# The residual store of a mixer and mixture-of-experts block: beta added by GpSimd instead of a pre-filled output

## The chip, the core and the metric

The kernel runs on one core of a Trainium2 chip. The metric is the device time of one execution, in microseconds. Before the change it was 831.39 us, the median of three runs (831.0, 831.39 and 835.28).

## The reference, cut to what matters

`x` has 8 samples of 512 tokens of 256 numbers. A small matrix product of `c` gives each sample six rows of 256 (shift, scale and gate of each half). The first half is a mixer, the second a router with the two best of 8 experts and a LayerNorm with `gamma` and `beta`.

```python
h = _layernorm(x) * (1 + ca) + sa
x = x + ga * _L0_attn_ref(h, ...)          # x1 in the kernel
h = _layernorm(x) * (1 + cb) + sb          # the router's rows
x = x + gb * _L0_ffn_ref(h, ...)           # ends with layer_norm(tgt + tgt2, gamma, beta)
```

So the output is `x1 + gb*beta + gb*gamma*norm(...)`. The middle term is one row of 256 for each sample, the same for its 512 tokens. It is called the beta row here.

## The kernel before, in words

One block is one sample: 512 tokens, as `SUB` = 4 tiles of 128 tokens. The mixer is a software pipeline over iterations `i` = 0 to 7 (`STAGES`, the list that every engine's `run` follows). Iteration `i` does the front of block `i` (projections, convolution, `fc`), the middle of block `i-1` (`out_proj`, `o_tile`, `x1`), and the routing of block `i-2` (`h2` rows, logits, ranks, scatter). Iterations 3 to 5 are a hardware loop, the others are written out. What follows the last iteration (middle of block 7, routing of 6 and 7) is called the transition here. Then come the experts over tiles of 256 tokens, and the final LayerNorm.

Each engine runs its own program in order, and semaphores tie them together. The places that matter are these.

- **SP** issues most transfers on one queue. At the start it stores the modulation rows to HBM (`modd`) and reads back `ga_row` (the gate) and `rt_row` (scale and shift of the router's input), each spread over 128 partitions. In iteration `i` it first fills block `i` of the output with the beta row, from HBM to HBM (L375). In iterations 1 to 5 it then loads the input of block `i+2` into `xa` (L382), once `xn_done` says that ScalarE has normalised the block before it (L672). The reload of `xr` and `ga_row` (L378, L379) waits until the previous block's `x1` is done.
- **DVE** in iteration `i` runs `o_tile(i-1, 0)`, `o_tile(i-1, 1)`, then `ln1_stats(i+2)` on `xa` (L924, L927), then `o_tile(i-1, 2)`. `o_tile` (L1054) writes `tmp` = PSUM x `ga_row`, and frees the PSUM bank that TensorE's `proj_gate(i, 2)` waits for (`t_done`). The Newton steps of the reciprocal square root (L962 to L973) end the iteration. TensorE's `spread_rstd` (L1551) of the next iteration waits for them.
- **GpSimd** (POOL) adds `x1 = tmp + xr` (`x1_add`, L524). Its iteration with routing is: `add_x1(i-2)`, one accumulating transfer of `x1` onto the filled output (L552), then `h2_rows(i-2)` (L564, L567, two operations for each tile), `x1_add(i-1)`, `payload` and the eight indirect transfers of `scatter(i-2)` (L544). After the last iteration come `add_x1(6)` and `h2_rows(6)`, for which TensorE's `turn_h2(6)` (L1595) waits.
- At the start POOL also waits for the zero rows of `moe_acc` (`acc_filled`, L370) and issues two indirect accumulates (L593) ahead of the first `x1_add`.
- The last block's `x1` stays in SBUF: `keep_x1_last` adds the beta row to it during the experts, from `rt_row`.

`xa`, `xr` and `xn` are parts of one buffer, so a transfer into any of them reads `front_pool<-in_x` in the profile. `x1` reads `x`, and `xn2` reads `xn`.

Of the kernel before, what the change touches and what calls it, by code (L numbers as in the profile page):

```python
# [28 lines left out]
ALU = mybir.AluOpType  # L29
# [3 lines left out]
P = 128  # L33
# [9 lines left out]
def adaln_kernel(nc, x, in_wT, convT, conv_b, ln_g, ln_b, fcT, fc_b, cproj, cproj_b, outT,  # L43
# [25 lines left out]
    with ExitStack() as ctx:  # L69
# [99 lines left out]
        ga_row = sb("ga_row", [P, D])  # L169
        rt_row = sb("rt_row", [P, 2, D])  # L170
# [70 lines left out]
        xn2_done rt_loaded h2_step h2_last_step beta_stored x1_stored row_done row_stored h2T_ps h2T_hi h2T_lo  # L241
# [30 lines left out]

        def block_rows(t, b):
            return t[b * SEQ:(b + 1) * SEQ, :] if isinstance(b, int) else t[bass.ds(b * SEQ, SEQ), :]

        def beta_row(b):
            src = modd[b:b + 1, 3:4, :] if isinstance(b, int) else modd[bass.ds(b, 1), 3:4, :]
            return src.rearrange("a r d -> a (r d)").partition_broadcast(SEQ)
# [58 lines left out]
        def _(sp):  # L337
# [29 lines left out]
            sp.dma_start(ga_row[:, :], mod_bc(0, 0, 1)).then_inc(S["ga_loaded"], 16)  # L367
            sp.dma_start(rt_row[:, :, :].rearrange("p r d -> p (r d)"), mod_bc(0, 1, 3)).then_inc(S["rt_loaded"], 16)
# [4 lines left out]
            def body(i, front, mid, route, pre, pre2):  # L373
                if front:
                    sp.dma_start(block_rows(out_rows, i), beta_row(i)).then_inc(S["beta_stored"], 16)  # L375
                if mid and not (isinstance(i, int) and i == 1):
                    sp.wait_ge(S["x1_done"], (i - 1) * SUB)
                    sp.dma_start(xr[:, :, :], rows_of(x_rows, i - 1)).then_inc(S["xr_loaded"], 16)  # L378
                    sp.dma_start(ga_row[:, :], mod_bc(i - 1, 0, 1)).then_inc(S["ga_loaded"], 16)  # L379
                if pre2 and not (isinstance(i, int) and i == 0):  # L380
                    sp.wait_ge(S["xn_done"], i + 2)
                    sp.dma_start(xa[:, :, :], rows_of(x_rows, i + 2)).then_inc(S["xa_loaded"], 16)  # L382
                if route:
                    b = i - 2
                    sp.wait_ge(S["row_done"], b * SUB + SUB)
                    sp.dma_start(rows_of(moe_acc, b), h2x[:, :, 0:D]).then_inc(S["row_stored"], 16)
                    sp.dma_start(rt_row[:, :, :].rearrange("p r d -> p (r d)"),
                                 mod_bc(b + 1, 1, 3)).then_inc(S["rt_loaded"], 16)
                if isinstance(i, int) and i == 2:

                    sp.wait_ge(S["w_lo"], 6)
                    load_w(sp, 0)
# [4 lines left out]
            sp.dma_start(ga_row[:, :], mod_bc(NB - 1, 0, 1)).then_inc(S["ga_loaded"], 16)  # L397
            sp.wait_ge(S["row_done"], (NB - 1) * SUB)
# [5 lines left out]

            sp.dma_start(rt_row[:, 0, :], mod_bc(NB - 1, 3, 4)).then_inc(S["rt_loaded"], 16)
# [59 lines left out]
        def _(pool):  # L465
# [50 lines left out]
            def x1_add(b, j):  # L516
                pool.wait_ge(S["t_done"], b * SUB + j + 1)
                if j == 0:
                    pool.wait_ge(S["xr_loaded"], (b + 1) * 16)
                    if not (isinstance(b, int) and b == 0):  # L520

                        pool.wait_ge(S["xn2_done"], b * SUB)
                        wait_alone(pool, S["x1_stored"], b * 16)
                pool.tensor_tensor(x1[:, j, :], tmp[:, j, :], xr[:, j, :], ALU.add).then_inc(S["x1_done"], 1)  # L524
# [23 lines left out]
            def add_x1(b):  # L548

                wait_alone(pool, S["x1_done"], (b + 1) * SUB)  # L550
                wait_alone(pool, S["beta_stored"], (b + 1) * 16)
                pool.dma_start(rows_of(out_rows, b), x1[:, :, :], accum_op=ALU.add).then_inc(S["x1_stored"], 16)  # L552

            def keep_x1_last():

                wait_alone(pool, S["rt_loaded"], (NB + 1) * 16)
                for j in range(SUB):
                    pool.tensor_tensor(x1[:, j, :], x1[:, j, :], rt_row[:, 0, :], ALU.add).then_inc(S["x1b_done"], 1)
# [11 lines left out]
            def body(i, front, mid, route, pre, pre2):  # L570
                if route:
                    b = i - 2
                    add_x1(b)
                    if not (isinstance(b, int) and b == 0):

                        pool.wait_ge(S["row_stored"], b * 16)
                        pool.wait_ge(S["scattered"], b * (32 * SUB))
                    h2_rows(b, h2x)
                if mid:
                    for j in range(SUB):  # L580
                        x1_add(i - 1, j)
                if route:
                    payload(i - 2, h2x)
                    scatter(i - 2, h2x)

# [11 lines left out]
            add_x1(NB - 2)  # L597
# [65 lines left out]
        def _(act):  # L663
# [246 lines left out]
            act.wait_ge(S["beta_stored"], NB * 16)  # L910
# [8 lines left out]
        def _(dve):  # L919
# [126 lines left out]
            def o_tile(b, j):  # L1046

                if j == 0:
                    dve.wait_ge(S["ga_loaded"], (b + 1) * 16)
                    if not (isinstance(b, int) and b == 0):  # L1050
                        dve.wait_ge(S["x1_done"], b * SUB)
# [62 lines left out]
            def x1_last(b, j):  # L1114
                if j == 0:
                    dve.wait_ge(S["xr_loaded"], (b + 1) * 16)
                    dve.wait_ge(S["xn2_done"], b * SUB)
                    dve.wait_ge(S["x1_stored"], b * 16)
# [733 lines left out]
```

## Time and profile before

| | |
|---|---|
| median of three runs | 831.39 us |
| the profiled execution | 832.78 us, its span 831.1 us |
| TensorE (PE) matmul busy | 708.2 us, 85% of the span |
| DVE, ACT, POOL busy | 537.1, 351.0, 401.8 us |
| granted TensorE clock, mean | 0.929 of 2.4 GHz |
| fills of the output (L375) | 8 of 512 KB, 10.9 us each to landing |
| stores of `x1` (L552) | 7 of 512 KB, 5.8 us each to landing |

Spans are counted from the first instruction. The profiled execution was 1.68 us longer than its span, and 1.39 us above the median. A busy share is an average over stages that wait for different things, so the rows further down are taken stage by stage: what an engine waited for is in brackets behind its instruction.

### The profile page before, as it was taken

The numbers are of one execution on the slowest core, as the hardware profiler recorded it, in microseconds if no ns is written. First come the engines' busy times: TensorE is split into PE (matmuls) and PEld (weight loads), VectorE is DVE, ScalarE is ACT, GpSimd is POOL, SyncE is SP. The second block draws the span as 40 slices with busy tenths as digits, with TensorE's granted clock in tenths as the row PEclk, the third lists the DMA queues.
The fourth block names the chain that finished last, engine by engine and source line by source line (L and its number), as shares of the span: only waits on it lengthen the run. The fifth ranks groups of instructions, "written<-read, shape, count | busy, mean of one in ns | idle before, by whom it ended". The sixth has DMA issues, their size and how long they took to land.

```text
span 831.1 us, 18388 instructions
## 1 busy us (share of the span) xinstructions
PE 708.2 (85%) x6366; PEld 546.0 (66%) x6366; DVE 537.1 (65%) x1273; ACT 351.0 (42%) x694; POOL 401.8 (48%) x489
## 2 busy tenths in 40 slices
PE   4996999999998995505998999999999999999800
PEld 3464565665656563404987899988899998889700
DVE  6883676868676777752758755557855555755557
ACT  4541646454545535122435333334533333433335
POOL 1253146455454547440555555555555555555523
PEclk9998999999999998756999999999999999999955
DMA  8214274544553424664535532325333333323478
GB/s 282 102 43 130 35 197 104 150 102 116 107 118 68 107 72 132 232 200 131 138 76 134 152 51 46 49 46 139 53 51 51 51 51 47 50 45 50 89 241 176
DMA packets 77595, 87.55 MB, mean 105 GB/s; under 512 B 16216, under 2 KB 68328, under 8 KB 77424
## 3 DMA queue, kind: packets, MB, share of 16 engines
q1 hardware_dynamic: 48672, 46.58, 19.8%
q0 software_dynamic: 18288, 25.18, 18.0%
q10 hardware_dynamic: 10592, 15.25, 5.4%
q8 instruction: 23, 0.38, 0.2%
q14 instruction: 20, 0.16, 0.1%
HBM read 54.11 MB, written 37.07 MB: 110 GB/s over the span
## 4 chain that ended last, share of the span: by engine, by line
PE 54%; DVE 14%; issue 9%; DMA 8%; ACT 7%; POOL 5%; DVEq 0%; POOLq 0%; SPq 0%; ACTq 0%
PE bank L292 16%; PE bank L293 16%; PE bank L294 16%; DMA moe_sum<-y_w,idcur 3%; DMA front_pool<-in_x 2%; DVE r_sb L1026 2%; PE bank L1766 2%; POOL x L524 1%; ACT xn L728 1%; PE bank L1509 1%; DVE sq L953 1%; DMA xm<-expert_lists 1%; POOL expert_lists L544 1%; POOL h2x L564 1%; ACT front_pool L672 1%
## 5 line engine op out<-in xcount | busy, mean ns | idle before, releaser
L882 ACT ACTIVATE r_sb<-bank,b1c 128x256 f32<-128x256 f32 x288 | 119.7, 473 | 239.1 <-PE bank L294 233.8
L638 POOL DMA_INDIRECT moe_sum<-y_w,idcur x72 | 118.0, 1639 | 168.0 <-DVE y_w L1400 147.0
L292 PE MATMUL bank<-xmT,weight_pool 128*128 128x256 f16 x400 | 110.2, 276 | 1.6 <-DVE xmT L1372 1.6
L293 PE MATMUL bank<-xmT,weight_pool 128*128 128x256 f16 x400 | 110.1, 275 | 0.0
L294 PE MATMUL bank<-xmT,weight_pool 128*128 128x256 f16 x400 | 110.1, 275 | 0.0
L292 PE MATMUL bank<-weight_pool,rT 128*128 128x256 f16 x400 | 109.1, 273 | 0.5 <-DVE rT L1389 0.5
L293 PE MATMUL bank<-weight_pool,rT 128*128 128x256 f16 x400 | 109.0, 273 | 0.0
L294 PE MATMUL bank<-weight_pool,rT 128*128 128x256 f16 x400 | 109.0, 273 | 0.0
L1389 DVE TENSOR_TENSOR rT<-r_sb,rT 128x512 f16<-128x512 f32 x144 | 100.8, 700 | 5.0
L1387 DVE CAST rT<-r_sb 128x512 f16<-128x512 f32 x144 | 65.3, 453 | 58.5 <-ACT r_sb L882 55.3
L1400 DVE SCALAR_TENSOR_TENSOR y_w<-bank,wcur,b2w 128x256 f32<-128x256 f32 x72 | 31.4, 477 | 94.0 <-PE bank L294 86.2
L544 POOL DMA_INDIRECT expert_lists<-h2x,slot_u x56 | 57.9, 1034 | 25.8 <-issue 15.2
L292 PE MATMUL bank<-xT,mixer_w 128*128 128x512 f16 x128 | 50.2, 392 | 10.5 <-DVE tmp L1054 7.6
L292 PE MATMUL bank<-front_pool,rT 128*128 128x256 f16 x176 | 48.0, 273 | 3.2 <-DVE rT L1389 3.2
L293 PE MATMUL bank<-xT,mixer_w 128*128 128x512 f16 x128 | 49.9, 390 | 0.0
L294 PE MATMUL bank<-xT,mixer_w 128*128 128x512 f16 x128 | 49.6, 388 | 0.0
L292 PE MATMUL bank<-xmT,front_pool 128*128 128x256 f16 x176 | 48.0, 273 | 0.3 <-issue 0.3
L524 POOL TENSOR_TENSOR x<-tmp,front_pool 128x256 f32<-128x256 f32 x28 | 20.6, 741 | 56.8 <-DVE tmp L1054 56.8
L293 PE MATMUL bank<-front_pool,rT 128*128 128x256 f16 x176 | 48.0, 273 | 0.0
L294 PE MATMUL bank<-front_pool,rT 128*128 128x256 f16 x176 | 48.0, 273 | 0.0
L293 PE MATMUL bank<-xmT,front_pool 128*128 128x256 f16 x176 | 48.0, 273 | 0.0
L294 PE MATMUL bank<-xmT,front_pool 128*128 128x256 f16 x176 | 48.0, 273 | 0.0
(262 smaller groups left out, 1779.7 us busy)
## 6 DMA issues: line engine op xcount, KB each, us to landing
xm<-expert_lists SPq DMA_DIRECT2D x37, 256.0 KB, 3.0
front_pool<-in_x SPq DMA_DIRECT2D x16, 512.0 KB, 3.9
out_x<-modulation_rows SPq DMA_DIRECT2D x8, 512.0 KB, 10.9
mixer_w<-in_W1T ACTq DMA_DIRECT2D x4, 1024.0 KB, 5.3
mixer_w<-in_W2T ACTq DMA_DIRECT2D x4, 1024.0 KB, 9.4
out_x<-x POOLq DMA_DIRECT2D x7, 512.0 KB, 5.8
moe_sum<-h2x SPq DMA_DIRECT2D x7, 512.0 KB, 4.4
weight_pool<-in_W1T ACTq DMA_DIRECT2D x3, 1024.0 KB, 5.0
```

Source lines behind the costliest of these rows:

```text
L292: pe.matmul(ps, sh, mh, start=first, stop=False)
L293: pe.matmul(ps, sh, ml, start=False, stop=False)
L294: return pe.matmul(ps, sl, mh, start=False, stop=last)
L524: pool.tensor_tensor(x1[:, j, :], tmp[:, j, :], xr[:, j, :], ALU.add).then_inc(S["x1_done"], 1)
L544: pool.indirect_dma_start(out=gathered, out_offset=bass.IndirectOffsetOnAxis(ap=slot_u[:, k, j:j + 1], axis=0), in_=rows[:, j, :], in_offs ...
L638: pool.indirect_dma_start(out=moe_acc, out_offset=bass.IndirectOffsetOnAxis(ap=idcur[:, j:j + 1], axis=0), in_=y_w[:, j, :], in_offset=Non ...
L882: act.activation(hf[:, c, :], bank[c // 2][:, (c % 2) * T:(c % 2 + 1) * T], ACT.Relu, bias=b1c[:, e * KF + c:e * KF + c + 1], scale=1 / WS)\
L1026: dve.scalar_tensor_tensor(out=r_sb[:, c, :], in0=bank[4 + c][:, :], scalar=cb16[:, c:c + 1], in1=gate_sb[:, c, :], op0=ALU.add, op1=ALU.m ...
L1387: dve.tensor_copy(hm[:, 0, 2 * q:2 * q + 2, :], pair).then_inc(S["hm_hi"], 1)
L1389: dve.tensor_tensor(hm[:, 1, 2 * q:2 * q + 2, :], pair, hm[:, 0, 2 * q:2 * q + 2, :], ALU.subtract).then_inc(S["hm_lo"], 1)
L1400: dve.scalar_tensor_tensor(out=y_w[:, j, :], in0=bank[4 + j][:, 0:D], scalar=wcur[:, j:j + 1], in1=b2w[:, j, :], op0=ALU.mult, op1=ALU.add ...
L1766: mm = pe.transpose(bank[6][:, o:o + P], xm[:, j, k * P:(k + 1) * P], ident[:, :])
```

## The change

The output is no longer filled. A new buffer `be_row` takes the beta row over 128 partitions. GpSimd adds it to `x1` tile by tile, writes the sum into `tmp` (which `x1_add` has just read), and stores `tmp` with a plain transfer, still from GpSimd's own queue. The call is now at the end of an iteration for block `i-1`, where it was at the start of the next one; behind the last iteration it has gone. SP loads `be_row` behind `ga_row`, for all but the first block after a wait for the four additions (`xb_done`). DVE's first `o_tile` of a block now waits until the store has read `tmp`, and GpSimd's first `x1_add` no longer waits for a store. `keep_x1_last` takes `be_row`.

```diff
@@ SP
             sp.dma_start(ga_row[:, :], mod_bc(0, 0, 1)).then_inc(S["ga_loaded"], 16)
+            sp.dma_start(be_row[:, :], mod_bc(0, 3, 4)).then_inc(S["be_loaded"], 16)
             sp.dma_start(rt_row[:, :, :].rearrange("p r d -> p (r d)"), mod_bc(0, 1, 3)).then_inc(S["rt_loaded"], 16)
...
             def body(i, front, mid, route, pre, pre2):
-                if front:
-                    sp.dma_start(block_rows(out_rows, i), beta_row(i)).then_inc(S["beta_stored"], 16)
                 if mid and not (isinstance(i, int) and i == 1):
                     sp.wait_ge(S["x1_done"], (i - 1) * SUB)
                     sp.dma_start(xr[:, :, :], rows_of(x_rows, i - 1)).then_inc(S["xr_loaded"], 16)
                     sp.dma_start(ga_row[:, :], mod_bc(i - 1, 0, 1)).then_inc(S["ga_loaded"], 16)
+                    sp.wait_ge(S["xb_done"], (i - 1) * SUB)
+                    sp.dma_start(be_row[:, :], mod_bc(i - 1, 3, 4)).then_inc(S["be_loaded"], 16)
...
             sp.dma_start(ga_row[:, :], mod_bc(NB - 1, 0, 1)).then_inc(S["ga_loaded"], 16)
+            sp.wait_ge(S["xb_done"], (NB - 1) * SUB)
+            sp.dma_start(be_row[:, :], mod_bc(NB - 1, 3, 4)).then_inc(S["be_loaded"], 16)
...
-            sp.dma_start(rt_row[:, 0, :], mod_bc(NB - 1, 3, 4)).then_inc(S["rt_loaded"], 16)
@@ GpSimd
                     if not (isinstance(b, int) and b == 0):
-                        pool.wait_ge(S["xn2_done"], b * SUB)
-                        wait_alone(pool, S["x1_stored"], b * 16)
+                        wait_alone(pool, S["xn2_done"], b * SUB)
...
-            def add_x1(b):
-                wait_alone(pool, S["x1_done"], (b + 1) * SUB)
-                wait_alone(pool, S["beta_stored"], (b + 1) * 16)
-                pool.dma_start(rows_of(out_rows, b), x1[:, :, :], accum_op=ALU.add).then_inc(S["x1_stored"], 16)
+            def store_x1(b):
+                wait_alone(pool, S["be_loaded"], (b + 1) * 16)
+                wait_alone(pool, S["x1_done"], (b + 1) * SUB)
+                for j in range(SUB):
+                    pool.tensor_tensor(tmp[:, j, :], x1[:, j, :], be_row[:, :], ALU.add).then_inc(S["xb_done"], 1)
+                wait_alone(pool, S["xb_done"], (b + 1) * SUB)
+                pool.dma_start(rows_of(out_rows, b), tmp[:, :, :]).then_inc(S["x1_stored"], 16)
...
                 if route:
                     b = i - 2
-                    add_x1(b)
...
                     scatter(i - 2, h2x)
+                if mid:
+                    store_x1(i - 1)
...
             run(pool, body)
-            add_x1(NB - 2)
             h2_rows(NB - 2, h2x_last)
@@ ScalarE
-            act.wait_ge(S["beta_stored"], NB * 16)
@@ DVE, o_tile
                     dve.wait_ge(S["ga_loaded"], (b + 1) * 16)
                     if not (isinstance(b, int) and b == 0):
-                        dve.wait_ge(S["x1_done"], b * SUB)
+                        dve.wait_ge(S["x1_stored"], b * 16)
@@ DVE, x1_last
-                    dve.wait_ge(S["x1_stored"], b * 16)
+                    dve.wait_ge(S["xb_done"], b * SUB)
```

SP, from the first read-back of the modulation rows to the load of block 3's input. Before (`out_x<-modulation_rows` is the fill):

```order
L367 DMA ga_row<-modulation_rows 128x256
L368 DMA rt_row<-modulation_rows 128x512
L370 DMA moe_sum<-filler 256x1x256
L375 DMA out_x<-modulation_rows 512x256 x2
L382 DMA front_pool<-in_x 128x4x256
L375 DMA out_x<-modulation_rows 512x256
```

and now:

```order
L361 DMA ga_row<-modulation_rows 128x256
L362 DMA be_row<-modulation_rows 128x256
L363 DMA rt_row<-modulation_rows 128x512
L365 DMA moe_sum<-filler 256x1x256
L377 DMA front_pool<-in_x 128x4x256
```

Two fills stood between the zero rows and the load of `xa`, and one behind it. Now nothing of the queue stands there, and the load of `be_row` is ahead of `rt_row`.

GpSimd, from the end of the last iteration to the first rows of block 6 (`expert_lists` is the scatter, `h2x<-` and `front_pool<-` are `h2_rows`). Before:

```order
L538 TENSOR_SCALAR ids<-ids 128x4
L544 DMA expert_lists<-h2x,slot_u 34816x264 x8
L552 DMA out_x<-x 128x4x256
L564 TENSOR_TENSOR front_pool<-xn,rt_row 128x256
L567 TENSOR_TENSOR front_pool<-front_pool,rt_row 128x256
```

and now:

```order
L532 TENSOR_SCALAR ids<-ids 128x4
L538 DMA expert_lists<-h2x,slot_u 34816x264 x8
L547 TENSOR_TENSOR tmp<-x,be_row 128x256 x4
L549 DMA out_x<-tmp 128x4x256
L561 TENSOR_TENSOR front_pool<-xn,rt_row 128x256
L564 TENSOR_TENSOR front_pool<-front_pool,rt_row 128x256
```

The store is in the same place between scatter and `h2_rows`, with four additions ahead of it. The same holds at the end of each iteration before.

## Rows read from the trace of the kernel before

**Rows 1.** Stretches: busy time of each engine (instructions), granted clock, DMA share, GB/s.

```profile
core 0: us, PE busy (x) PEld busy (x) DVE busy (x) ACT busy (x) POOL busy (x), PEclk, DMA share, GB/s
41.00:62.00 21.00, 20.10 (x139) 13.07 (x138) 17.94 (x48) 9.88 (x17) 10.62 (x10) 1.00 0.15 43
62.00:83.00 21.00, 13.40 (x97) 9.14 (x96) 6.71 (x23) 4.15 (x9) 7.90 (x7) 0.84 0.49 128
...
136.00:173.00 37.00, 36.11 (x339) 22.37 (x338) 26.78 (x79) 19.41 (x37) 19.27 (x26) 0.95 0.45 112
```

**Rows 2.** Chain of work that ended last, 60 to 80 us: start, us, what.

```profile
64.62 11.86 DMA front_pool<-in_x
...
78.43 0.32 DVE tmp L1054
```

**Rows 3.** SP's timeline, 57 to 66 us: start, us, queue, line, operation.

```profile
57.97 1.40 SPq L375 DMA_DIRECT2D out_x<-modulation_rows  x2
64.62 0.39 SPq L382 DMA_DIRECT2D front_pool<-in_x  x1
```

**Rows 4.** DVE's timeline at the same place; in brackets the idle time before and what ended it.

```profile
76.50 1.41 DVE L924 BATCH_NORM_STATS2 bn<-front_pool 128x6 f32<-128x256 f32 x4 [8.66 <-DMA front_pool<-in_x]
```

**Rows 5.** TensorE's timeline around its stall.

```profile
70.92 0.27 PE L294 MATMUL bank<-comp_w,sT 128*128 128x256 f16 x1
78.79 0.61 PE L292 MATMUL bank<-xT,mixer_w 128*128 128x512 f16 x1 [7.60 <-DVE tmp L1054]
...
82.01 0.38 PE L294 MATMUL bank<-xT,mixer_w 128*128 128x512 f16 x1
82.22 0.38 PE L292 MATMUL bank<-xT,mixer_w 128*128 128x512 f16 x1
```

**Rows 6.** Transfers issued from 58 to 60 us: issues, KB each, median us to landing.

```profile
out_x<-modulation_rows SPq DMA_DIRECT2D x2, 512.0 KB, 11.7
```

**Rows 7.** The same input load issued at 80.25, 107.73 and 119.47 us (three stretches).

```profile
front_pool<-in_x SPq DMA_DIRECT2D x1, 512.0 KB, 3.6
...
front_pool<-in_x SPq DMA_DIRECT2D x1, 512.0 KB, 4.6
...
front_pool<-in_x SPq DMA_DIRECT2D x1, 512.0 KB, 9.6
```

**Rows 8.** GpSimd's timeline behind the last scatter of an iteration, 169 to 176 us.

```profile
169.37 1.44 POOL L552 DMA_DIRECT2D out_x<-x  x1
175.74 0.73 POOL L564 TENSOR_TENSOR h2x<-xn,rt_row 128x256 f32<-128x256 f32 x1 [4.92 <-ACT xn L728]
```

**Rows 9.** DVE's timeline in the same iteration and the next, then TensorE's.

```profile
171.27 0.17 DVE L971 SCALAR_TENSOR_TENSOR rstd<-newton 128x12 f32<-128x12 f32 x1
...
181.74 0.42 DVE L1054 TENSOR_TENSOR tmp<-bank,ga_row 128x256 f32<-128x256 f32 x1 [0.66 <-PE bank L294]
...
173.84 0.60 PE L1551 MATMUL bank<-ident,rstd 128*128 128x128 f32 x4
```

**Rows 10.** GpSimd's timeline: two additions back to back, then the transition.

```profile
78.81 1.41 POOL L524 TENSOR_TENSOR x<-tmp,front_pool 128x256 f32<-128x256 f32 x2 [10.51 <-DVE tmp L1054]
...
322.00 1.45 POOL L552 DMA_DIRECT2D out_x<-x  x1
322.89 1.32 POOL L564 TENSOR_TENSOR front_pool<-xn,rt_row 128x256 f32<-128x256 f32 x1
...
328.77 1.05 POOL L567 TENSOR_TENSOR front_pool<-front_pool,rt_row 128x256 f32<-128x256 f32 x1
```

**Rows 11.** TensorE's timeline at the transition, then DVE's.

```profile
329.88 1.97 PE L1595 MATMUL bank<-ident,front_pool 128*128 128x128 f32 x8 [4.93 <-POOL front_pool L567]
...
323.66 0.58 DVE L971 SCALAR_TENSOR_TENSOR rstd<-newton 128x4 f32<-128x4 f32 x1
...
335.37 0.43 DVE L1054 TENSOR_TENSOR tmp<-bank,ga_row 128x256 f32<-128x256 f32 x1 [2.17 <-PE bank L294]
```

**Rows 12.** Transfers by line: issues, KB each, median us to landing (two lines).

```profile
out_x<-x POOLq DMA_DIRECT2D x7, 512.0 KB, 5.8
...
moe_sum<-front_pool SPq DMA_DIRECT2D x1, 512.0 KB, 12.2
```

More of the change, by code:

```diff
@@ L169, in adaln_kernel @@
         ga_row = sb("ga_row", [P, D])
+        be_row = sb("be_row", [P, D])
         rt_row = sb("rt_row", [P, 2, D])
@@ L240, in adaln_kernel @@
         u_ps u_scaled s_f32 s_hi s_lo o_ps t_done xr_loaded ga_loaded x1_done
-        xn2_done rt_loaded h2_step h2_last_step beta_stored x1_stored row_done row_stored h2T_ps h2T_hi h2T_lo
+        xn2_done rt_loaded h2_step h2_last_step be_loaded xb_done x1_stored row_done row_stored h2T_ps h2T_hi h2T_lo
         router_hi router_lo         lg_ps mask_step mask_done weights_done rank_ps slot_step slots_done fill_rows_ready
@@ L271, in mod_bc @@
             return src.rearrange("a r d -> a (r d)").partition_broadcast(P)
[L273 to L278, printed above, removed]
         def col(t, b):
@@ L546, in scatter @@
                             in_=rows[:, j, :], in_offset=None).then_inc(S["scattered"], 16)
-            def add_x1(b):
+            def store_x1(b):
+                wait_alone(pool, S["be_loaded"], (b + 1) * 16)
                 wait_alone(pool, S["x1_done"], (b + 1) * SUB)
-                wait_alone(pool, S["beta_stored"], (b + 1) * 16)
-                pool.dma_start(rows_of(out_rows, b), x1[:, :, :], accum_op=ALU.add).then_inc(S["x1_stored"], 16)
+                for j in range(SUB):
+                    pool.tensor_tensor(tmp[:, j, :], x1[:, j, :], be_row[:, :], ALU.add).then_inc(S["xb_done"], 1)
+                wait_alone(pool, S["xb_done"], (b + 1) * SUB)
+                pool.dma_start(rows_of(out_rows, b), tmp[:, :, :]).then_inc(S["x1_stored"], 16)
             def keep_x1_last():
-                wait_alone(pool, S["rt_loaded"], (NB + 1) * 16)
+                wait_alone(pool, S["be_loaded"], NB * 16)
                 for j in range(SUB):
-                    pool.tensor_tensor(x1[:, j, :], x1[:, j, :], rt_row[:, 0, :], ALU.add).then_inc(S["x1b_done"], 1)
+                    pool.tensor_tensor(x1[:, j, :], x1[:, j, :], be_row[:, :], ALU.add).then_inc(S["x1b_done"], 1)
             def h2_rows(b, rows):
```

## The prediction

> **What bounds the kernel now.** I read the stretches first, then the chain of waits, then the timelines where the change touches an engine. A steady iteration of the mixer has TensorE busy for 36.11 of 37.00 us [rows 1], so work on other engines costs nothing there as long as it keeps inside its gaps. The first stretch with middle work, 62 to 83 us, has 13.40 of 21.00 and a mean clock of 0.84 [rows 1]. The chain says why: the load of block 3's input is issued at 64.62 and lands 11.86 us later, and only then do its statistics and the third `o_tile` run, at 78.43 [rows 2]. DVE is idle for 8.66 us on that load [rows 4], and TensorE, done with `out_proj` at 70.92 + 0.27 = 71.19, starts `proj_gate` at 78.79, 7.60 us later [rows 5]. SP had issued two fills at 57.97 [rows 3], which take 11.7 us to landing in the median [rows 6], on the queue in which the load then follows. The same load takes 3.6 and 4.6 us in quieter places, and 9.6 us behind 2 MB of weights [rows 7]. The second place is the transition. There GpSimd goes from the last scatter to the store at 322.00 and straight on to `h2_rows` at 322.89, whose last step (328.77 + 1.05) releases TensorE after 4.93 us of idleness [rows 10, 11].
>
> **The change, part by part.**
>
> *The fills go, first at the start.* In front of the `xa` load there are then `ga_row`, `be_row`, `rt_row` and the zero rows; of what is left, GpSimd's two accumulates run beside it. I take the landing as 4.6 us, the slower of the quiet rows, because of these accumulates; 3.6 and 9.6 are the ends [rows 7]. So it lands at 64.62 + 4.6 = 69.2 instead of 76.5. From DVE's start on the statistics to TensorE's start it was 78.79 - 76.50 = 2.29 us [rows 4, 5], so the third `o_tile` would release TensorE at 71.5, with TensorE free at 71.19. Gain: 78.79 - 71.5 = **7.3 us** (7.6 with a landing of 3.6 us, when TensorE itself is the limit; 2.3 with 9.6 us).
>
> *The clock.* After the stall the first eight matmuls of 512 columns took 82.01 - 78.79 = 3.22 us, against 0.21 us each afterwards [rows 5], which is the 1.2 GHz level against 2.4 GHz. At full clock they take 8 x 0.21 = 1.7 us. With a stall of some 0.3 us in place of 7.6 I expect no fall. Gain: **1.5 us** (0 if it falls anyway).
>
> *The other fills* land where nothing waits: in steady iterations the loads come back long before use, and TensorE is busy. Counted as 0. The cover is that TensorE's work is the longest there, not that transfers are short.
>
> *`be_row` at the start* puts one more issue (about 0.4 us) and 128 KB ahead of the zero rows, for which GpSimd waits before its first `x1_add`. That addition may be up to 1 us later. DVE needs it before the statistics on `xa`, which still wait for the landing at 69.2. Cost 0 (up to 0.3 us if the load lands at 68.2).
>
> *Four additions for each block on GpSimd.* Two back to back take 1.41 us [rows 10], so four take 2.8 us, and with the wait for the last of them 2.9 us. In a steady iteration they start where the store did, at 169.37. From there the store held GpSimd for 322.89 - 322.00 = 0.89 us, and `h2_rows` waited for ScalarE until 175.74 [rows 8, 10]. After: 169.37 + 2.9 + 0.89 = 173.2, still 2.5 us early. Cost 0; without the gap it would be 2.9 us an iteration.
>
> *The store is 2.9 us later, and DVE waits for it.* Issued at 172.3, with 5.8 us to landing as the accumulating one had [rows 12], it is through at 178.1; the next block's first `o_tile` is at 181.74 [rows 9]. 3.6 us to spare. Behind that wait all of DVE's program is queued, and TensorE's `proj_gate` behind it, so this matters below. At the transition the store goes at 324.9, and even with the 12.2 us that a store took beside the weight loads [rows 12] it lands at 337.1. `o_tile(7, 0)`, at 335.37 [rows 11], will be 2.9 us later, at 338.3. Cost 0.
>
> *SP waits for `xb_done`* between `ga_row` and `be_row`. In a steady iteration that lasts to 172.3; the queue's next issue waits for ScalarE until after 180 anyway, and `be_row` itself is wanted a whole iteration later. Cost 0. The `rt_row` load of the beta row at the end goes, worth nothing: nobody waits for it.
>
> *The transition.* Here the additions have no gap: the chain goes scatter, store, `h2_rows`, `turn_h2(6)`. It is 2.9 us later, and everything behind it (top-2, scatter of block 7, first expert tile) hangs on that chain. Cost: **2.9 us**, ends 2.0 (if the plain store's issue is cheaper than 0.89) and 3.6 (if GpSimd's operations stretch beside DVE's, as the first of `h2_rows` did, 1.32 us against 0.73 [rows 8, 10]).
>
> *GpSimd's additions beside DVE's Newton steps.* At 323.66 a Newton step of 0.17 us took 0.58 us beside GpSimd's `h2_rows` [rows 9, 11], so 0.4 us for one step. The additions now begin at 169.37, and the steps end at 171.27 + 0.17 = 171.44, against TensorE's need at 173.84 [rows 9]: 2.4 us to spare, the tightest of the iterations. Six steps slowed by 0.4 us fit exactly. Cost 0 (up to 0.4 us). The Trainium skill, SBUF — State Buffer, section on the two separate sides, is stricter: a DVE operation with two SBUF inputs and a GpSimd one that reads SBUF lock each other out for a whole instruction. By that rule DVE could lose the whole length of the additions, 2.8 us against the 2.4, and the sum would be 0.4 us worse for that iteration. The trace agrees that there is such a slowing, with 0.58 us against 0.17.
>
> *Sum:* -7.3 - 1.5 + 2.9 = -5.9 us. Against the profiled execution, 832.78 - 5.9 = 826.9; that execution was 1.39 us above the median of 831.39, so I predict **825.5 us**. What a measurement of this kernel can tell from no change is about 0.5%, 4.2 us.
>
> **The rivals.**
>
> *A. The clock falls elsewhere.* A steady iteration has a mean clock of 0.95 with TensorE almost always busy [rows 1]: it runs at the 1.2 GHz level for about a tenth of 37 us, which costs half of that, 1.8 us. The iteration of the stall has no second such piece. With the stall gone the fall may come later in the same iteration. For it: all steady iterations show it. Against: the stretch of 41 to 62 us, which ends the first iteration without such a stall, has a clock of 1.00 [rows 1]. Then -5.9 + 1.8 = -4.1, **827.3 us**.
>
> *B. The load was late for other reasons* (the accumulates, the broadcast rows). Landing in 9.6 us [rows 7], gain 2.3 us, and a stall of some 5 us may keep the fall of the clock: -2.3 + 2.9 = +0.6, **832.0 us**, no change to be seen. Against: nothing but 256 KB of accumulates is left beside it, and the 9.6 us had 2 MB ahead.
>
> *C. The store becomes the wait: slower.* The first `o_tile` of a block needs the store's landing, and the store is issued only after scatter and additions. It decides once landing exceeds 181.74 - 172.3 = 9.4 us. With 12.2 us [rows 12] the price is 2.8 us in each of five iterations (blocks 2 to 6), 14 us: 825.5 + 14 = **839.5 us**. For: it is on the queue of eight scatters. Against: so was the accumulating store, which landed in 5.8 us in the median of seven, and a plain store has less to do.
>
> *D. The fills do not go*, or the order differs: the order of SP's queue excludes that.
>
> **How the numbers follow.** Forecast 0.62, A 0.2, B 0.1, C 0.08. The forecast's own ends are 831.39 - 7.6 - 1.5 + 2.0 = 824.3 and 831.39 - 7.3 - 1.5 + 0.4 + 3.6 = 826.6; A's upper end is 1.8 us above that, 828.4. With 0.6 to 0.8 us on either side for what two medians differ by, the range is **823.5 to 829.0**. It leaves out B and C, 0.18 together. Faster by over 0.5% (below 827.2): the forecast and half of A, 0.72. Within 0.5%: the rest of A and nearly all of B, 0.19. Slower: C and a little of B, 0.09.
>
> **What would show it.** Right: the `xa` load lands within 5 us, DVE's idle time on it is about 1 us in place of 8.66, TensorE's 7.60 us gap is under 1 us, and the clock of 62 to 83 us is near 1. Then four additions of 0.7 us before each store, still some 2 us of idle time before the steady `h2_rows`, and a gap before `turn_h2(6)` of about 7.8 us in place of 4.93. Wrong: DVE idle before a first `o_tile` on `out_x<-tmp`, or `h2_rows` starting with no idle time in steady iterations, or a span of the experts that differs.

## The result, and the profile after

The changed kernel took 828.41 us in the median of 8 runs (827.28 to 831.38), the kernel before 831.91 us in 8 runs beside it (830.88 to 835.28). The ratio is 0.9962, with a 95% interval of 0.9943 to 0.998: 0.4% faster, where the forecast of 825.5 us stood for 0.7%. The same kernel was timed again with the second set of experiments: 829.7 us in 12 runs, ratio 0.9953 [0.9934, 0.9972]. The profiled execution took 830.12 us.

The page of the profile after:

```profile
span 828.4 us, 18409 instructions
...
PE 703.1 (85%) x6366; PEld 545.0 (66%) x6366; DVE 548.4 (66%) x1273; ACT 351.8 (42%) x694; POOL 416.7 (50%) x517
...
PEclk9999999999999996757999999999999999999955
```

Against the table before, DVE is busy for 11 us more and POOL for 15 us more. The POOL part is the 28 additions less the cheaper store issues. DVE has as many instructions as before (1273) and no new work, so some of them take longer.

**At the start the change did what it should.** The load is issued at the same time as before [rows 3], and lands so (the issues of DMA in 62 to 66 us, KB and us to landing in the last columns):

```profile
front_pool<-in_x SPq DMA_DIRECT2D x1, 512.0 KB, 3.9
```

DVE's timeline from there on (start, duration, line, operation, and the idle time before it with its releaser):

```profile
68.70 1.41 DVE L920 BATCH_NORM_STATS2 bn<-front_pool 128x6 f32<-128x256 f32 x4 [0.70 <-DMA front_pool<-in_x]
70.25 0.38 DVE L923 BATCH_NORM_AGGREGATE mean_var<-bn 128x2 f32<-128x6 f32 x4
70.55 0.39 DVE L1050 TENSOR_TENSOR tmp<-bank,ga_row 128x256 f32<-128x256 f32 x1
```

TensorE's timeline, the last `out_proj` work and the first `proj_gate`:

```profile
71.09 0.27 PE L288 MATMUL bank<-comp_w,sT 128*128 128x256 f16 x1
71.19 0.38 PE L286 MATMUL bank<-xT,mixer_w 128*128 128x512 f16 x1
```

The same stretch by windows (length, busy time of PE, PEld, DVE, ACT and POOL, granted clock, share and GB/s of DMA):

```profile
62.00:83.00 21.00, 21.00 (x221) 13.98 (x220) 13.19 (x33) 9.97 (x19) 10.34 (x11) 1.00 0.38 102
```

The load lands after 3.9 us where it took 11.86 [rows 2]. DVE's idle time on it is 0.70 us in place of 8.66 [rows 4], TensorE's gap of 7.60 us [rows 5] has gone, and TensorE is busy in all 21.00 us at a clock of 1.00, where it was 13.40 us at 0.84 [rows 1].

**In the steady iterations something new stands.** DVE's timeline of the Newton steps that end iteration 3:

```profile
159.56 0.17 DVE L960 TENSOR_SCALAR newton<-newton 128x12 int32<-128x12 int32 x1
159.76 0.17 DVE L963 SCALAR_TENSOR_TENSOR newton<-newton 128x12 f32<-128x12 f32 x1
159.97 0.77 DVE L965 TENSOR_TENSOR newton<-newton 128x12 f32<-128x12 f32 x1
160.77 0.65 DVE L967 SCALAR_TENSOR_TENSOR newton<-newton 128x12 f32<-128x12 f32 x1
161.45 0.64 DVE L963 SCALAR_TENSOR_TENSOR newton<-newton 128x12 f32<-128x12 f32 x1
162.12 0.65 DVE L965 TENSOR_TENSOR newton<-newton 128x12 f32<-128x12 f32 x1
162.80 0.60 DVE L967 SCALAR_TENSOR_TENSOR newton<-newton 128x12 f32<-128x12 f32 x1
163.43 0.17 DVE L963 SCALAR_TENSOR_TENSOR newton<-newton 128x12 f32<-128x12 f32 x1
```

POOL beside it, with the additions, the store, and the first step of `h2_rows`:

```profile
160.60 2.77 POOL L547 TENSOR_TENSOR tmp<-x,be_row 128x256 f32<-128x256 f32 x4
164.17 0.83 POOL L549 DMA_DIRECT2D out_x<-tmp  x1 [0.81 <-POOL tmp L547]
166.08 0.72 POOL L561 TENSOR_TENSOR h2x<-xn,rt_row 128x256 f32<-128x256 f32 x1 [1.08 <-ACT xn L725]
```

And PE, which needs `rstd`:

```profile
164.14 0.65 PE L1547 MATMUL bank<-ident,rstd 128*128 128x128 f32 x4 [1.31 <-DVE rstd L967]
```

Five steps of 0.17 us each take 0.60 to 0.77 us, so the chain is 3.31 - 5 x 0.17 = 2.46 us longer, and TensorE waits for it for 1.31 us. GpSimd itself still has 1.08 us to spare before `h2_rows`, and the store of `tmp`, with 3.6 us to landing, holds nobody up.

**At the transition** POOL's timeline answers to [rows 10], PE's and DVE's to [rows 11]:

```profile
314.45 2.75 POOL L547 TENSOR_TENSOR tmp<-x,be_row 128x256 f32<-128x256 f32 x4
317.82 0.82 POOL L549 DMA_DIRECT2D out_x<-tmp  x1 [0.62 <-POOL tmp L547]
318.67 0.75 POOL L561 TENSOR_TENSOR front_pool<-xn,rt_row 128x256 f32<-128x256 f32 x1
...
324.78 0.72 POOL L564 TENSOR_TENSOR front_pool<-front_pool,rt_row 128x256 f32<-128x256 f32 x1
```

```profile
317.68 0.65 PE L1547 MATMUL bank<-ident,rstd 128*128 128x128 f32 x4 [1.60 <-DVE rstd L967]
325.56 1.75 PE L1591 MATMUL bank<-ident,front_pool 128*128 128x128 f32 x7 [7.22 <-POOL front_pool L564]
```

```profile
331.19 0.42 DVE L1050 TENSOR_TENSOR tmp<-bank,ga_row 128x256 f32<-128x256 f32 x1 [2.31 <-PE bank L288]
```

From the end of the scatter to the first rows it is 318.67 - 314.45 = 4.2 us, where the store alone took 0.89. The wait of `spread_rstd(7)` is 1.60 us, the wait of `turn_h2(6)` 7.22 in place of 4.93.

**Where the time went**, with the two profiled executions cut at `spread_rstd`, `turn_h2(6)` and `o_tile(7, 0)`:

| stretch | before | after | difference |
|---|---|---|---|
| start to `spread_rstd` of iteration 2 | 99.27 | 90.18 | -9.09 |
| next five iterations | 187.49 | 189.01 | +1.52 |
| iteration 7 | 37.54 | 38.49 | +0.95 |
| to `turn_h2(6)` | 5.58 | 7.88 | +2.30 |
| to `o_tile(7, 0)` | 5.49 | 5.63 | +0.14 |
| the rest | 495.73 | 497.21 | +1.48 |
| span | 831.1 | 828.4 | -2.7 |

Iteration 7 and the stretch behind it have to be read together. GpSimd is through with its last scatter 35.2 us after `spread_rstd` of iteration 7 in both traces (322.00 - 286.76 and 314.45 - 279.19). From there to the end of `h2_rows` it needs 7.82 us before [rows 10] and 11.05 us now (324.78 + 0.72 - 314.45). That is 3.2 us, and the two rows together are 0.95 + 2.30 = 3.25 us.

The rest (last row but one) is scatter: in the traces of all kernels of this study it lies between 494.9 and 498.0 us, without a pattern by what the kernel does in the mixer.

### The profile page after: what moved, and what is told of

The parts are those of the page before. It is cut to its first block, busy times and chain, and to the rows that moved or that the text cites. A ratio compares the mean times of both kernels' runs of the same rounds, so it can differ in the third digit from the quotient of the medians.

```text
span 828.4 us, 18409 instructions
## 1 busy us (share of the span) xinstructions
PE 703.1 (85%) x6366; PEld 545.0 (66%) x6366; DVE 548.4 (66%) x1273; ACT 351.8 (42%) x694; POOL 416.7 (50%) x517
## 4 chain that ended last, share of the span: by engine, by line
PE 52%; DVE 18%; issue 10%; ACT 7%; POOL 6%; DMA 5%; POOLq 1%; DVEq 1%; SPq 0%; ACTq 0%
PE bank L286 16%; PE bank L287 16%; PE bank L288 16%; DMA moe_sum<-y_w,idcur 3%; PE bank L1762 2%; POOL expert_lists L538 2%; DVE r_sb L1022 2%; POOL x L518 1%; DVE fin_st L1406 1%; DMA xm<-expert_lists 1%; DVE newton L965 1%; DVE weight_pool L1221 1%; POOL h2x L561 1%; ACT front_pool L678 1%; DVE newton L963 1%
## 5 line engine op out<-in xcount | busy, mean ns | idle before, releaser
L286 PE MATMUL bank<-xT,mixer_w 128*128 128x512 f16 x128 | 49.2, 384 | 3.2 <-DVE xT L1010 2.9
L287 PE MATMUL bank<-xT,mixer_w 128*128 128x512 f16 x128 | 49.0, 383 | 0.0
L288 PE MATMUL bank<-xT,mixer_w 128*128 128x512 f16 x128 | 49.0, 383 | 0.0
```

The lines of the kernel that those rows point to most:

```text
L286: pe.matmul(ps, sh, mh, start=first, stop=False)
L287: pe.matmul(ps, sh, ml, start=False, stop=False)
L288: return pe.matmul(ps, sl, mh, start=False, stop=last)
```

## The experiments

The first theory was that the late load is worth 9 us, and that the additions on GpSimd give half of it back, through DVE's Newton steps and at the transition. Its rivals were that the fills, or accumulating against storing, carry a cost of their own, and that one of the two places of loss is all of it.

**e1: the fills stay, but behind the load.** It is the kernel before with its accumulating stores; only the places of the fills on SP's queue differ, and the fill of block 0 gets a semaphore of its own.

```diff
             def body(i, front, mid, route, pre, pre2):
-                if front:
-                    sp.dma_start(block_rows(out_rows, i), beta_row(i)).then_inc(S["beta_stored"], 16)
...
+                if isinstance(i, int) and i == 1:
+                    sp.dma_start(block_rows(out_rows, 0), beta_row(0)).then_inc(S["beta0_stored"], 16)
+                if front and not (isinstance(i, int) and i == 0):
+                    sp.dma_start(block_rows(out_rows, i), beta_row(i)).then_inc(S["beta_stored"], 16)
```

> The kernel before, with the fills of blocks 0 and 1 issued behind the load of block 3's input, and later fills behind that iteration's load. No additions on GpSimd. Theory 1 (the gain is the late load, the losses are the additions): the load lands within 5 us, the third o_tile is some 7.8 us earlier, spread_rstd of iteration 2 is at about 90.2 us as in the changed kernel, no Newton step over 0.3 us in the steady iterations, and the gap before turn_h2(6) stays at about 5 us. Whole: 7 to 9 us faster than before, so 823 to 825 us. Theory 2 (what was lost after the start is the clock or chance, not the additions): the start gains the same 9 us, but half of it is lost by the end as in the changed kernel: 827 to 829 us.

It took 820.82 us (817.95 to 823.95, 6 runs) against 832.37, ratio 0.9869 [0.9839, 0.9899]: three times the gain of the change, and more than the 7 to 9 us expected. The load lands after 4.4 us, and DVE waits 1.23 us for it:

```profile
69.23 0.43 DVE L929 BATCH_NORM_STATS2 bn<-front_pool 128x6 f32<-128x256 f32 x1 [1.23 <-DMA front_pool<-in_x]
```

No Newton step that ends one of the iterations 2 to 6 is longer than 0.36 us (0.30 was expected). All eight fills and all seven accumulating stores are still there, so the gain of the start comes from who is ahead on the queue, and not from fewer bytes to the output. The same kernel again, as e8:

> The kernel with the fills behind the load once more: 820 to 823.5 us, 8.5 to 12 us faster than before, with other iterations at a clock of 1.00 than in its first profile. If its first result was chance in the falls of the clock, 825 us or more.

820.21 us (819.16 to 824.5), ratio 0.9852 [0.9834, 0.9871]. In the traces of e1 and e8 `turn_h2(6)` is 9.7 us earlier in the mean than in two traces of the kernel before, and 8.9 of it lie in the iteration with the load. The medians differ by 11.6 and 12.0 us. What makes up the rest is open.

**e2: the additions alone**, in the kernel before, into a buffer that nobody reads:

```diff
                 wait_alone(pool, S["x1_done"], (b + 1) * SUB)
                 wait_alone(pool, S["beta_stored"], (b + 1) * 16)
+                for j in range(SUB):
+                    pool.tensor_tensor(scratch[:, j, :], x1[:, j, :], filler[:, 0, 0:D], ALU.add)
```

> The kernel before, with four additions of x1 into a buffer that nobody reads ahead of each accumulating store; fills as before. Theory 1: the additions stretch five Newton steps of each steady iteration to 0.6 to 0.8 us and put 2.9 us into the transition; whole 3 to 5 us slower than before, 835 to 837 us (up to 2 us less where falls of the clock go). Theory 2: Newton steps stay at 0.17 us, at most 1 us slower outside the transition, whole within 3 us of before.

838.99 us (838.43 to 839.73), ratio 1.0086 [1.0063, 1.0109], above what was expected: 28 operations on an engine that is half idle cost 6.6 us. The late load is still there (DVE waits 9.89 us for it).

**e3: the additions apart from each other.** Addition `j` comes right behind `x1_add` `j`, in GpSimd's waits for DVE, so that none is left beside the Newton steps:

```diff
@@ x1_add
+                if j == 0:
+                    pool.wait_ge(S["be_loaded"], (b + 1) * 16)
+                pool.wait_ge(S["x1_done"], b * SUB + j + 1)
+                pool.tensor_tensor(tmp[:, j, :], x1[:, j, :], be_row[:, :], ALU.add).then_inc(S["xb_done"], 1)
@@ store_x1
-                wait_alone(pool, S["be_loaded"], (b + 1) * 16)
-                wait_alone(pool, S["x1_done"], (b + 1) * SUB)
-                for j in range(SUB):
-                    pool.tensor_tensor(tmp[:, j, :], x1[:, j, :], be_row[:, :], ALU.add).then_inc(S["xb_done"], 1)
```

> The changed kernel, with each tile's addition right behind that tile's x1_add, where GpSimd waits for DVE's next o_tile; the store stays at the end of the iteration. Theory 1: Newton steps are back at 0.17 us, TensorE no longer waits for rstd, the transition costs no more than before (gap before turn_h2(6) about 5 us), and the whole is 4 to 6 us faster than the changed kernel: 822.5 to 825 us. Theory 2: the same time as the changed kernel within 1.5 us.

827.27 us (822.52 to 831.44, 12 runs), ratio 0.9936 [0.9911, 0.9961]: a miss. The steady Newton steps are as short as in e1, and iteration 7 with the stretch to `turn_h2(6)` is as short as before (42.70 us), but the additions now fall on another chain of small DVE steps, the top-2 of the router. POOL, and DVE beside it:

```profile
180.88 0.72 POOL L522 TENSOR_TENSOR tmp<-x,be_row 128x256 f32<-128x256 f32 x1
```

```profile
180.68 0.19 DVE L1083 TENSOR_TENSOR eq<-lg,top 128x32 f32<-128x32 f32 x1
180.91 0.75 DVE L1084 TENSOR_TENSOR sc<-eq,iota_f 128x32 f32<-128x32 f32 x1
181.69 0.19 DVE L1085 TENSOR_REDUCE top<-sc 128x4 f32<-128x32 f32 x1
```

TensorE waits for the end of that chain, which it does not in e1:

```profile
183.98 0.19 PE L1612 MATMUL bank<-chosen,before 128*128 128x32 f16 x1 [0.52 <-DVEq L1096]
```

This wait is 0.52 to 0.67 us in three iterations looked at. It is a part of the price that moved with the additions; iterations 2 to 6 take 187.9 us together, and the rest of the difference to e1 was not taken apart.

**e4: only the last additions and their store behind `h2_rows(6)`**, which takes them off the chain of the transition:

```diff
-                if mid:
+                if mid and not (isinstance(i, int) and i == NB - 1):
                     store_x1(i - 1)
...
             h2_rows(NB - 2, h2x_last)
+            store_x1(NB - 2)
```

> The changed kernel, with only block 6's additions and store moved behind h2_rows(6). Theory 1: the gap before turn_h2(6) shrinks by about 3.8 us against the changed kernel (additions 2.8, store 0.9), though o_tile(7, 0) may then wait for the store of tmp, beside the weight loads; if it does not, 3 to 4 us faster than the changed kernel, if it does, 0 to 2 us. Theory 2 (the transition is bound by ScalarE's s rows and TensorE, not by GpSimd): within 1 us of the changed kernel.

834.13 us (829.99 to 838.3, 12 runs), ratio 1.002 [0.9995, 1.0045]: worse than the changed kernel, where it was expected to be at least as fast. The stretch to `turn_h2(6)` did shrink, from 7.88 to 2.27 us. But the store now meets the weight loads, and DVE waits for its landing. The issues of DMA in 325.5 to 327 us, then DVE:

```profile
weight_pool<-in_W2T ACTq DMA_DIRECT2D x1, 1024.0 KB, 18.2
out_x<-tmp POOLq DMA_DIRECT2D x1, 512.0 KB, 10.7
moe_sum<-front_pool SPq DMA_DIRECT2D x1, 512.0 KB, 14.5
```

```profile
336.68 0.42 DVE L1051 TENSOR_TENSOR tmp<-bank,ga_row 128x256 f32<-128x256 f32 x1 [8.98 <-DMA out_x<-tmp]
```

That is rival C's mechanism, made by an edit. The store of the changed kernel is issued at 317.82, eight steps of `h2_rows` earlier, and lands after 3.7 us. The weight loads are issued only between 321 and 325.4 us.

**e5: memsets for the additions.** Four memsets stand in their place, with the same semaphore. They are shorter, 0.39 us each against 0.69. This kernel leaves the beta row out of blocks 0 to 6 and stores `tmp` as DVE wrote it.

```diff
-                    pool.tensor_tensor(tmp[:, j, :], x1[:, j, :], be_row[:, :], ALU.add).then_inc(S["xb_done"], 1)
+                    pool.memset(scratch[:, j, :], 0.0).then_inc(S["xb_done"], 1)
```

> The changed kernel, with each of the four additions replaced by a memset of 128x400 in a buffer that nobody reads; the beta term is left out of the output of blocks 0 to 6, and what is stored is tmp as DVE left it. A GpSimd operation here only writes SBUF. If the additions slow the Newton steps through GpSimd's reads, the steps with two inputs (TENSOR_TENSOR, SCALAR_TENSOR_TENSOR) stay at 0.17 us beside the memsets and TensorE waits for rstd at most 0.2 us. If any GpSimd operation slows DVE, steps beside them take 0.3 to 0.45 us.

One execution took 823.61 us, beside 832.99 for the kernel before. POOL, and DVE beside it:

```profile
160.99 1.56 POOL L548 MEMSET scratch<- 128x400 f32 x4
```

```profile
160.20 0.17 DVE L959 TENSOR_SCALAR newton<-mean_var 128x12 f32<-128x12 f32 x1 [0.19 <-DVE mean_var L943]
160.41 2.18 DVE L960 TENSOR_SCALAR newton<-newton 128x12 int32<-128x12 int32 x1
162.62 0.17 DVE L961 TENSOR_SCALAR newton<-newton 128x12 int32<-128x12 int32 x1
162.82 0.17 DVE L964 SCALAR_TENSOR_TENSOR newton<-newton 128x12 f32<-128x12 f32 x1
```

One step with one SBUF input was held through all four memsets. One iteration later they fell beside steps with two inputs, POOL at 198.77 and DVE:

```profile
198.77 1.56 POOL L548 MEMSET scratch<- 128x400 f32 x4
```

```profile
198.78 0.17 DVE L966 TENSOR_TENSOR newton<-newton 128x12 f32<-128x12 f32 x1
199.00 0.17 DVE L968 SCALAR_TENSOR_TENSOR newton<-newton 128x12 f32<-128x12 f32 x1
```

Nothing is slowed there, nor at 234.11 us, where they meet two-input steps again; that first iteration takes 35.86 us. So a busy GpSimd, or its semaphore, does not by itself hold a two-input step; which DVE step waits depends on what GpSimd's instruction does. Here an operation that only writes leaves the two-input steps alone and holds a `TENSOR_SCALAR`; an addition, which reads, holds the two-input ones (and the `TENSOR_SCALAR` ones too, 0.64 to 0.75 us each in the changed kernel's second trace). Memset and addition differ in more than the reading, and this is one execution. TensorE waited 0.84 and 1.07 us for `rstd` where a `TENSOR_SCALAR` was held; at most 0.2 was expected.

**e6: no additions.** `x1` is stored plainly and the beta row is left out of blocks 0 to 6. The fills stay away and `be_row` is loaded as in the changed kernel. The waits around `x1` and `tmp` are those of before again, and SP waits for its own last load of `be_row` in place of the additions.

```diff
-                for j in range(SUB):
-                    pool.tensor_tensor(tmp[:, j, :], x1[:, j, :], be_row[:, :], ALU.add).then_inc(S["xb_done"], 1)
-                wait_alone(pool, S["xb_done"], (b + 1) * SUB)
-                pool.dma_start(rows_of(out_rows, b), tmp[:, :, :]).then_inc(S["x1_stored"], 16)
+                pool.dma_start(rows_of(out_rows, b), x1[:, :, :]).then_inc(S["x1_stored"], 16)
```

> The changed kernel without additions: x1 itself is stored plainly, and the waits on x1 are those of before; the beta term is left out of the output of blocks 0 to 6. Theory 1 (additions are the whole loss, filling and accumulating cost only the late load): as fast as the kernel with the fills behind the load, 819 to 822.5 us, gap before turn_h2(6) 5 to 6 us. Rival (the fills and accumulates still cost something in steady iterations): 2 us or more faster than that kernel.

822.95 us (821.15 to 824.44), ratio 0.9876 [0.9849, 0.9904], as e1 within the intervals (0.9869 and 0.9852). So that the fills are gone, and that the store is plain, brings nothing measurable beyond the place of the load, and the `be_row` loads cost nothing measurable. What separates the changed kernel (829.7 in the same set) from this one is the additions, with DVE's wait for the store and SP's wait for the additions: 6.8 us. The gap before `turn_h2(6)` was expected at 5 to 6 us and is 2.30: iteration 7 itself is longer (39.18 us, clock 0.91), and the two together are 42.13 us, against 43.1 in e1.

**Both kernels once more.**

> The changed kernel once more, beside the kernel without additions. If falls of the clock come by chance from run to run, the iterations that had a clock of 1.00 in its first profile are partly at 0.95 here, with the whole within 2 us of 828.4; where an iteration has a fall, TensorE's wait for rstd is under 0.3 us, where it has none, 1.0 to 1.6 us. If the additions are what keeps the clock up, the same iterations are at 1.00 again.

> The kernel before once more, for a second trace. If falls of the clock come by chance, one or more steady iterations have none, and such an iteration takes 35.2 us in place of 37.0. If before always has a fall in each, all are at 0.95 and 37.0 us again.

The changed kernel gave 829.7 us, as above, and the kernel before 830.38 us in one execution. Windows of two steady iterations in this second trace of the kernel before (the clock is the third number from the end):

```profile
138.41:173.78 35.37, 34.52 (x338) 21.95 (x337) 26.12 (x79) 19.42 (x36) 19.89 (x26) 1.00 0.46 107
173.78:210.82 37.04, 36.16 (x339) 22.38 (x338) 27.23 (x80) 19.40 (x36) 19.27 (x26) 0.95 0.57 121
```

Two of e1:

```profile
162.84:199.64 36.80, 36.03 (x338) 22.46 (x337) 26.90 (x80) 19.41 (x36) 19.93 (x26) 0.95 0.44 116
199.64:234.76 35.12, 34.35 (x338) 22.05 (x337) 26.47 (x80) 19.40 (x36) 19.94 (x26) 1.00 0.58 125
```

And the end of the Newton steps in the iteration of the kernel before that ran at 1.00:

```profile
172.77 0.17 DVE L971 SCALAR_TENSOR_TENSOR rstd<-newton 128x12 f32<-128x12 f32 x1
```

```profile
173.78 0.60 PE L1551 MATMUL bank<-ident,rstd 128*128 128x128 f32 x4
```

Two of the changed kernel's first trace:

```profile
164.14:201.42 37.28, 34.91 (x338) 21.79 (x338) 28.64 (x80) 19.59 (x36) 21.84 (x30) 1.00 0.29 99
201.42:238.52 37.10, 34.92 (x337) 22.25 (x338) 28.57 (x80) 19.59 (x36) 21.77 (x31) 1.00 0.30 101
```

This is where the 2.4 us to spare came from. The same iteration of the same kernel before is 37.0 us at a clock of 0.95 in one execution [rows 1] and 35.37 us at 1.00 in the other. Most of what the prediction read as slack was the time that TensorE loses to the fall of its clock in that iteration. Without a fall TensorE is at `spread_rstd` 1.7 us sooner: the steps end at 172.94, it starts at 173.78, so 0.84 us are to spare in place of 2.4 (0.7 to 1.1 in such iterations of e1, e8, e6 and e7). The longer Newton chain is then what it waits for. The changed kernel's second trace shows the same from the other side: with a fall (clock 0.95) an iteration takes 37.10 to 37.54 us with no wait for `rstd`, without one 36.87 us with a wait of 1.25 us. Without additions it is 37 or 35.2 us, with them it is about 37 us either way.

The falls may not be independent of the additions. In iterations 2 to 5 the clock is 1.00 in 11 of 16 in the four traces with the additions beside the Newton steps (changed kernel twice, e2, e4), and in 7 of 24 in the six without any (before twice, e1, e8, e6, e7). Whether TensorE's wait for `rstd` helps to keep its clock up was not tested. If it does, the additions give a part of their price back.

**e7: a version that beats both.** e1, and the last accumulating store goes out ahead of the eight scatters of iteration 7, so that it is off the chain of the transition.

```diff
                     for j in range(SUB):
                         x1_add(i - 1, j)
+                if isinstance(i, int) and i == NB - 1:
+                    add_x1(NB - 2)
                 if route:
                     payload(i - 2, h2x)
...
-            add_x1(NB - 2)
```

> The kernel with the fills behind the load, and block 6's accumulating store issued between x1_add(6) and the scatter of block 5, where GpSimd waits for the slots anyway. Theory 1 (at the transition every instruction ahead of h2_rows(6) on GpSimd is on the path): iteration 7 and the transition together are 0.9 us shorter, 42.2 us in place of 43.1, and the whole is 0 to 1.5 us faster than the same kernel without this step. Rival (the store's transfer slows the scatter or the later loads): the same or slower.

817.74 us (817.15 to 820.79, 5 runs) against 832.2, ratio 0.984 [0.9817, 0.9863]; e8 ran beside it with 0.9852. In POOL's timeline the rows now follow the last scatter directly:

```profile
308.77 0.96 POOL L546 DMA_INDIRECT expert_lists<-h2x,slot_u  x1 [0.30 <-issue]
309.74 0.74 POOL L569 TENSOR_TENSOR front_pool<-xn,rt_row 128x256 f32<-128x256 f32 x1
```

Iteration 7 and the stretch to `turn_h2(6)` take 42.19 us together, where they took 43.11 in e8. The trace shows this saving, while the intervals of the two medians overlap.

**The traces side by side** (us; each figure the mean of the traces of the kernels named):

| stretch | fills ahead of the load: before (two), e2 | no additions, load early: e1, e8, e6, e7 | four additions in a row: after (two), e4 |
|---|---|---|---|
| the iteration with the load, 1 | 43.6 | 34.2 | 34.3 |
| iterations 2 to 6 together | 187.5 and 184.1 before, 188.8 e2 | 183.9 | 188.5 |

The first column holds kernels with and without additions, so its second row gives them one by one. The memsets of e5 leave 34.6 and 184.6 us, the additions of e3 34.6 and 187.9.

## Why the prediction was right or wrong

- **The late load** was read rightly, in cause and size. Forecast: landing after 4.6 us, DVE's idle time about 1 us, TensorE's gap under 1, a clock near 1, in all 8.8 us. Measured: 3.9 us, 0.70, none, 1.00, and 9.1 us in all to `spread_rstd` of iteration 2. e1 produced it without the rest of the change.
- **Rival A** takes place in some executions: the same iteration is 32.95 us at a clock of 1.00 in the changed kernel's first trace and 35.20 at 0.95 in its second, 2.2 us more. Its argument, that all steady iterations show the fall, was wrong. They show it in one execution and not in the next, which costs 1.7 us each time.
- **The step that failed is "GpSimd's additions beside DVE's Newton steps", costed at 0.** Two parts of it were wrong. The one that mattered is the slack: 2.4 us was read from an iteration at a clock of 0.95, and without a fall only 0.7 to 1.1 us are there. The other is the price of one step: 0.4 us was taken from a single row (0.58 us), and it is 0.43 to 0.60 us for each of five steps. That changed little, 2.5 us together and not 2.4. Worked out with 0.8 us of slack the additions would have cost 2.5 - 0.8 = 1.7 us in an iteration without a fall, and the traces show 35.2 against 37.1 there; in one with a fall they cost next to nothing. In the means of the table iterations 2 to 6 lose 188.5 - 183.9 = 4.6 us against the kernels that load early and add nothing. Against the kernel before, whose own falls come and go, it is between 0.9 (188.4 against 187.5) and 4.9 us (189.0 against 184.1). The wait for `rstd` is the largest piece of it (1.05 to 1.31 us in four of five iterations of the first trace); the rest lies in matmuls shown longer and was not taken apart. The prediction also called its iteration the tightest, though at the end of iteration 7 TensorE already waited 0.51 us for `rstd` in the kernel before.
- The Trainium skill's rule, weighed there against the row (SBUF — State Buffer, section on the two separate sides), was the better guide: it locks a whole DVE instruction out for a whole GpSimd one. The trace agrees: a step of 0.17 us takes 0.60 to 0.77 us, about an addition's 0.7. The prediction gave the rule 0.4 us for one iteration; the slack was again the error.
- **The transition** cost more than its 2.9 us: 46.37 us from `spread_rstd` of iteration 7 to `turn_h2(6)` against 43.12, so 3.25 us. The mechanism was right: GpSimd's chain between the last scatter and the end of `h2_rows` is 3.2 us longer, and that is all of it. The term that was too small is the wait for the last addition, 0.62 us where 0.1 was counted. `turn_h2(6)` waits 7.22 us (forecast 7.8), and `spread_rstd(7)` waits 1.60 us for `rstd` in place of 0.51, but neither adds to the 3.25: e1 has no additions, the latter wait is 1.94 us there, and its 43.12 us are those of before. The upper end of 3.6 us had been put down to `h2_rows` stretching beside DVE, from its first operation of 1.32 us. That operation takes 1.31 or 1.32 us in the traces where an accumulating store is issued right ahead of it, and 0.74 or 0.75 us in all others. e4 put the last additions elsewhere and turned them into a wait for the store; in e3, with the additions in earlier gaps, the stretch is back at 42.70 us.
- **The steady `h2_rows` and the `be_row` loads** cost nothing, as forecast: e6 has the loads and is as fast as e1. Of the forecast 2.5 us of idle time before `h2_rows` 1.08 are left: additions, wait and store take 4.40 us where 3.79 were counted, and the rows can start 5.48 us behind the last scatter where it was 6.37. That SP's new wait costs nothing has no run of its own, since e6 takes it out.
- **Rival C** did not come about. The plain store lands in 3.7 us in the median, below the 5.8 assumed, and in both traces of the changed kernel no first `o_tile` waits for it. e4 shows that its mechanism is real: 10.7 us to landing beside the weight loads and 8.98 us of waiting. **Rival B** is out, since the load lands in 3.9 us, and **rival D**, since no fill is left.

**The sum**, by the means of the two traces of each kernel: 43.1 to 34.1 at the start, 185.8 to 188.7 in iterations 2 to 6, 42.9 to 46.6 in iteration 7 and up to `turn_h2(6)`, so -9.0 + 2.9 + 3.7 = -2.4 us in all. The forecast had -8.8, 0 and +2.9. That the measured 828.41 us lies inside its range of 823.5 to 829.0 is in part luck: the upper part of that range was made for rival A and a dearer transition, while the additions beside the Newton steps had 0.4 us in it. The medians say -3.5 in the first set and -3.3 in the second; the 1 us between is not explained, and the executions of the kernel before alone lie up to 9 us apart (828.46 to 837.17 in the set of e1).

## What to carry to other kernels

A transfer that is late costs by what is ahead of it on its queue: moving the fills behind the load (e1) brought 11.6 us, while removing them and paying with compute brought 3.5. Before an operation is put on an idle GpSimd as free, look for chains of small dependent operations that DVE runs beside it; here four additions of 0.7 us made five steps of 0.17 us nearly four times as long. And read slack only from iterations at the full clock: what a lower clock seems to leave free can be gone in the next execution.

## What was not expected of the hardware

- A DVE step of 128x12 numbers takes as long as the GpSimd addition beside it, 0.60 to 0.77 us in place of 0.17 (changed kernel, first trace). The first held step starts at 159.97, before the addition's recorded 160.60; where exactly GpSimd takes hold is not settled by these records.
- Four memsets back to back held one `TENSOR_SCALAR` for 2.18 us (2.31 and 1.92 in two other iterations), through instruction boundaries, and no two-input step. The Trainium skill, SBUF — State Buffer, section Who interferes with whom, has the DVE operations of its two-port mode contend with GpSimd. That fits the memset runs if the `TENSOR_SCALAR` is one of these, which no run here shows.
- The granted clock of one and the same iteration was 0.95 or 1.00 from one execution to the next, at 1.7 us each. What decides it stays open, and so does whether short waits of TensorE keep it up.
- 512 KB from SBUF land in 3.7 us as a plain store (median of seven; 3.4 in e6), and in 5.8 us as an accumulating one [rows 12]. Outside e4 no first `o_tile` waited for a store, and e6 and e1 take the same time within their intervals.
